# Final layernorm of all rows during the last expert, and that expert's rows normalised in slot tiles and scattered to the output

### What is the reference?

```python
import jax, jax.numpy as jnp

def reference(L0_attn_x, L0_attn_Wq, L0_attn_Wk, L0_attn_Wv, L0_attn_Wo,
              L0_ffn_Wg, L0_ffn_W1, L0_ffn_b1, L0_ffn_W2, L0_ffn_b2):
    def _L0_attn_ref(x, Wq, Wk, Wv, Wo):
        Q = jax.nn.elu(x @ Wq.T) + 1.0
        Kf = jax.nn.elu(x @ Wk.T) + 1.0
        V = x @ Wv.T
        KV_sum = jnp.cumsum(Kf[..., :, None] * V[..., None, :], axis=1)
        K_sum = jnp.cumsum(Kf, axis=1)
        num = jnp.einsum('bsk,bskm->bsm', Q, KV_sum)
        den = jnp.einsum('bsk,bsk->bs', Q, K_sum)[..., None]
        return (num / (den + 1e-06)) @ Wo.T

    def _L0_ffn_ref(x, Wg, W1, b1, W2, b2):      # E = 8 experts, K = 512, H = 1024, F = 4096
        b, s, h = x.shape
        Sm = jnp.swapaxes(jax.nn.softmax(jnp.einsum('bsh,eh->bse', x, Wg), axis=-1), 1, 2)
        G, I = jax.lax.top_k(Sm, K)              # each expert picks 512 of the 2048 tokens
        ex = jnp.take_along_axis(x[:, None, :, :], I[..., None], axis=2)
        h1 = jax.nn.gelu(jnp.einsum('bekh,ehf->bekf', ex, W1) + b1[None, :, None, :])
        out = G[..., None] * (jnp.einsum('bekf,efh->bekh', h1, W2) + b2[None, :, None, :])
        return jnp.zeros_like(x).at[jnp.arange(b)[:, None, None], I].add(out)

    x = L0_attn_x                                # (8, 2048, 1024) float32
    x = _layernorm(x + _L0_attn_ref(x, L0_attn_Wq, L0_attn_Wk, L0_attn_Wv, L0_attn_Wo))
    x = _layernorm(x + _L0_ffn_ref(x, L0_ffn_Wg, L0_ffn_W1, L0_ffn_b1, L0_ffn_W2, L0_ffn_b2))
    return x                                     # _layernorm: (x - mean) / sqrt(var + 1e-5)
```

### What was edited?

The loads of the 16 chunks no longer wait for the last expert's scatter-adds. They wait for those of the expert before it, and every second one for the weight piece whose ring slot it overwrites (the chunks now lie in slots 2 to 9). The chunks are normalised and stored without the last expert's share: twelve in VectorE's order ahead of the evictions of that expert's first half, four between its two halves. The 512 rows that the last expert picked are gathered from x1acc into xsel (in the space of exg and exT0). The eviction of that expert adds xsel to the gated result, statistics are made for each half, and each slot tile is normalised on ScalarE in outsb and written over the rows of the output by an indirect DMA, once all 16 chunk stores have landed.

```diff
--- before.py
+++ after.py
@@ -98,8 +98,10 @@
 
         xn = [outsb[:]] + [two_slots(i).rearrange("p (c d) -> p c d", d=D)
                            for i in (8, 10, 12)]
-        x2 = ring[:, 0:8, :].rearrange("p s f -> p (s f)").bitcast(F32).rearrange(
+        x2 = ring[:, 2:10, :].rearrange("p s f -> p (s f)").bitcast(F32).rearrange(
             "p (c d) -> p c d", d=D)
+        xsel = [t.bitcast(F32).rearrange("p (c d) -> p c d", d=D)
+                for t in (exg[:].rearrange("p s d -> p (s d)"), exT2[0][:])]
         pre_f = two_slots(6)
         wkvq_f = pre_f[:, 0:1536]
         woT_f = pre_f[0:QD, 1536:2560]
@@ -195,6 +197,12 @@
         lnv = sb("lnv", [128, NCH])
         rstd2 = sb("rstd2", [128, NCH])
         shift2 = sb("shift2", [128, NCH])
+        fin = e_sb[:].rearrange("p c e -> p (c e)")
+        fin_st = fin[:, 0:48].rearrange("p (s v) -> p s v", s=NS)
+        fin_mv = fin[:, 48:56].rearrange("p (s v) -> p s v", s=NS)
+        fin_ln = fin[:, 56:60]
+        fin_rstd = fin[:, 60:64]
+        fin_shift = fin[:, 64:68]
 
         bank = [st_.enter_context(nc.psum_tensor(f"bank{i}", [128, 512], F32))
                 for i in range(8)]
...
@@ -310,8 +325,10 @@
                     out=x1acc[512 * g:512 * (g + 1), :].rearrange("(c p) d -> p c d", p=128),
                     in_=xn[g]).then_inc(s_x1st, 16)
 
-            sync.wait_ge(s_gsc, 16 * NS * E)
+            sync.wait_ge(s_gsc, 16 * NS * (E - 1))
             for c in range(NCH):
+                if c % 2 == 0:
+                    sync.wait_ge(s_tffn, piece_done((E - 1) * NPC + 2 + c // 2))
                 sync.dma_start(out=x2[:, c, :],
                                in_=x1acc[128 * c:128 * (c + 1), :]).then_inc(s_x2ld[c], 16)
             for c in range(NCH):
@@ -392,7 +409,22 @@
                     gathers(e + 1)
                 if k == 12 and e + 2 < E:
                     b2load(e + 2)
-            scatter_adds(E - 1)
+            gpsimd.wait_ge(s_ext, NS * E)
+            gpsimd.wait_ge(s_gsc, 16 * NS * (E - 1))
+            for sN in range(NS):
+                gpsimd.indirect_dma_start(
+                    xsel[sN // 2][:, sN % 2, :], None,
+                    x1acc, IOA(idx2[(E - 1) % 2][:, sN:sN + 1], 0),
+                ).then_inc(s_xsel, 16)
+            gpsimd.wait_ge(s_ost, 16 * NCH)
+            for i in range(NS):
+                sN = S_ORDER[1][i]
+                gpsimd.wait_ge(s_fnorm, i + 1)
+                gpsimd.indirect_dma_start(
+                    out_d, IOA(idx2[(E - 1) % 2][:, sN:sN + 1], 0),
+                    outsb[:, sN, :], None,
+                ).then_inc(s_fout, 16)
+            gpsimd.wait_ge(s_fout, 16 * NS)
 
         @block.tensor
         def _(tensor):
@@ -808,10 +840,9 @@
 
             picks(0)
             slots_of(0)
-            for e in range(E):
-                if e + 1 < E:
-                    picks(e + 1)
-                    slots_of(e + 1)
+            for e in range(E - 1):
+                picks(e + 1)
+                slots_of(e + 1)
                 for hh in range(2):
                     for i in range(NS):
                         sN = S_ORDER[hh][i]
@@ -828,14 +859,51 @@
                 vg(vector.bn_stats(half_st[:, c, 6:12], x2[:, c, 512:1024]))
                 vector.bn_aggr(mv[:, c, :], half_st[:, c, :]).then_inc(s_var2, 1)
 
-            stats2(0)
-            for c in range(NCH):
-                if c + 1 < NCH:
-                    stats2(c + 1)
+            def shift_of(c):
                 vector.wait_ge(s_rstd2, c + 1)
                 vector.scalar_tensor_tensor(shift2[:, c:c + 1], mv[:, c, 0:1], -1.0,
                                             rstd2[:, c:c + 1], ALU.mult,
                                             ALU.mult).then_inc(s_shift2, 1)
+
+            def last_half(hh, i):
+                e = E - 1
+                sN = S_ORDER[hh][i]
+                hs = slice(512 * hh, 512 * (hh + 1))
+                vector.wait_ge(s_tffn, out_done(e, hh, i))
+                vector.scalar_tensor_tensor(outsb[:, sN, hs], PS4[sN][:],
+                                            G2[e % 2][:, sN:sN + 1],
+                                            xsel[sN // 2][:, sN % 2, hs],
+                                            ALU.mult, ALU.add).then_inc(s_vffn, 1)
+                vector.wait_ge(s_vffn, e * V_FFN + NS * hh + i + 1)
+                vg(vector.bn_stats(fin_st[:, sN, 6 * hh:6 * hh + 6], outsb[:, sN, hs]))
+
+            EARLY_CH = 12
+            stats2(0)
+            for c in range(EARLY_CH):
+                stats2(c + 1)
+                shift_of(c)
+            vector.wait_ge(s_xsel, 16 * NS)
+            for i in range(NS):
+                last_half(0, i)
+            for c in range(EARLY_CH, NCH):
+                if c + 1 < NCH:
+                    stats2(c + 1)
+                shift_of(c)
+
+            def fin_var(i):
+                sN = S_ORDER[1][i]
+                last_half(1, i)
+                vector.bn_aggr(fin_mv[:, sN, :], fin_st[:, sN, :]).then_inc(s_fvar, 1)
+
+            fin_var(0)
+            for i in range(NS):
+                sN = S_ORDER[1][i]
+                if i + 1 < NS:
+                    fin_var(i + 1)
+                vector.wait_ge(s_frstd, i + 1)
+                vector.scalar_tensor_tensor(fin_shift[:, sN:sN + 1], fin_mv[:, sN, 0:1], -1.0,
+                                            fin_rstd[:, sN:sN + 1], ALU.mult,
+                                            ALU.mult).then_inc(s_fshift, 1)
 
         @block.scalar
         def _(scalar):
@@ -945,6 +1013,23 @@
                 scalar.activation(x2[:, c, :], x2[:, c, :], AF.Identity,
                                   bias=shift2[:, c:c + 1],
                                   scale=rstd2[:, c:c + 1]).then_inc(s_norm2, 1)
+
+            def fin_rstd_of(i):
+                sN = S_ORDER[1][i]
+                scalar.wait_ge(s_fvar, i + 1)
+                scalar.activation(fin_ln[:, sN:sN + 1], fin_mv[:, sN, 1:2], AF.Ln,
+                                  bias=C_EPS).then_inc(s_fln, 1)
+                scalar.wait_ge(s_fln, i + 1)
+                scalar.activation(fin_rstd[:, sN:sN + 1], fin_ln[:, sN:sN + 1], AF.Exp,
+                                  scale=-0.5).then_inc(s_frstd, 1)
+
+            for i in range(NS):
+                sN = S_ORDER[1][i]
+                fin_rstd_of(i)
+                scalar.wait_ge(s_fshift, i + 1)
+                scalar.activation(outsb[:, sN, :], outsb[:, sN, :], AF.Identity,
+                                  bias=fin_shift[:, sN:sN + 1],
+                                  scale=fin_rstd[:, sN:sN + 1]).then_inc(s_fnorm, 1)
 
     return nc
 
```

More of the change, by code:

```diff
@@ L279, in build_program @@
         s_ost = sem("s_ost")
+        s_xsel = sem("s_xsel")
+        s_fvar = sem("s_fvar")
+        s_fln = sem("s_fln")
+        s_frstd = sem("s_frstd")
+        s_fshift = sem("s_fshift")
+        s_fnorm = sem("s_fnorm")
+        s_fout = sem("s_fout")
         s_vself = sem("s_vself")
```

### What does the profiler show before the change?

How to read it: one execution, slowest core, us unless ns; L and a number is a source line. 1 busy time by engine, 2 the same in 40 slices (tenths; PEclk the granted TensorE clock), 3 DMA queues, 4 the chain that set the end, 5 groups by cost and what they waited for, 6 DMA issues and landing times.

```text
span 1221.6 us, 12638 instructions; the slowest of 8 cores (1211.6 to 1221.6 us)
## 1 busy us (share of the span) xinstructions
PE 1023.5 (84%) x4875; PEld 457.7 (37%) x4875; DVE 194.6 (16%) x565; ACT 272.4 (22%) x407; POOL 181.3 (15%) x225
## 2 busy tenths in 40 slices
PE   2767205999999999999999999999999999999600
PEld 0322102444444444444444444444444444444200
DVE  1455671000100010001000100100010000000043
ACT  0333103310241123013301330133013301330044
POOL 0013303200302030103200320032002200200200
PEclk9666557999999999999999999999999999999855
DMA  9677978999999999999999999999999999920289
GB/s 269 200 249 163 225 129 140 173 189 173 174 167 182 171 174 162 189 172 159 163 188 175 145 164 188 167 142 168 187 164 153 173 182 172 164 48 1 36 237 346
DMA packets 38521, 208.30 MB, mean 171 GB/s; under 512 B 4352, under 2 KB 4736, under 8 KB 21568
## 3 DMA queue, kind: packets, MB, share of 16 engines
q0 software_dynamic: 27968, 163.61, 79.4%
q1 hardware_dynamic: 9552, 42.73, 10.4%
q10 hardware_dynamic: 944, 1.17, 0.3%
HBM read 303.98 MB, written 37.75 MB: 280 GB/s over the span
## 4 chain that ended last, share of the span: by engine, by line
PE 81%; DVE 6%; DMA 4%; issue 3%; ACT 3%; POOL 1%; ACTq 1%; DVEq 0%; POOLq 0%; SPq 0%
PE bank L554 37%; PE bank L575 37%; DMA b1f<-b 2%; PE bank L580 2%; DVE sq_scr L733 2%; PE bank L531 1%; ACT ring L945 1%; DMA x1acc<-outsb,idx 1%; DMA ring<-x1acc 1%; ACT exT L916 1%; PE bank L424 1%; PE bank L407 1%; PE bank L486 1%; DVE ring L706 1%; PE bank L488 1%
## 5 line engine op out<-in xcount | busy, mean ns | idle before, releaser
L554 PE MATMUL bank<-exT,ring 128*128 128x512 bf16 x2048 | 454.7, 385 | 13.3 <-ACT exT L916 12.8
L575 PE MATMUL bank<-ring,big 128*128 128x512 bf16 x2048 | 456.5, 379 | 0.0
L554 PEld LDWEIGHTS bank<-exT,ring 128*128 128x128 bf16 x2048 | 201.7, 99 | 260.4 <-issue 28.5
L575 PEld LDWEIGHTS bank<-ring,big 128*128 128x128 bf16 x2048 | 194.8, 98 | 236.2 <-issue 12.7
L927 ACT ACTIVATE big<-bank,b1f 128x512 bf16<-128x512 f32 x256 | 175.9, 688 | 287.2 <-PE bank L554 287.2
L330 POOL DMA_DIRECT2D ring<-w x128 | 73.8, 587 | 470.0 <-PE bank L554 203.5
L821 DVE TENSOR_SCALAR outsb<-bank,G 128x512 f32<-128x512 f32 x64 | 48.0, 751 | 599.6 <-PE bank L580 599.6
L916 ACT ACTIVATE exT<-bank 128x1024 bf16<-128x1024 bf16 x32 | 32.5, 1024 | 455.5 <-PE bank L531 455.5
L354 POOL DMA_INDIRECT x1acc<-outsb,idx x32 | 50.7, 1583 | 107.8 <-DVE outsb L821 99.4
L338 POOL DMA_INDIRECT exg<-x1bf,idx x32 | 33.1, 1035 | 146.3 <-DVE idx L803 139.6
L802 DVE COPY dg<-bank 128x20 f32<-128x20 f32 x8 | 1.4, 179 | 293.3 <-DMA x1acc<-outsb,idx 264.1
(11 more groups left out here) (151 smaller groups left out, 316.5 us busy)
## 6 DMA issues: line engine op xcount, KB each, us to landing
ring<-w POOLq DMA_DIRECT2D x128, 1024.0 KB, 31.4
big<-xT SPq DMA_DIRECT2D x4, 2048.0 KB, 14.4
ring<-x1acc SPq DMA_DIRECT2D x16, 512.0 KB, 14.0
out<-ring SPq DMA_DIRECT2D x16, 512.0 KB, 16.9
ring<-x SPq DMA_DIRECT2D x3, 2048.0 KB, 20.4
x1acc<-ring SPq DMA_DIRECT2D x3, 2048.0 KB, 9.6
x1bf<-ring POOLq DMA_DIRECT2D x3, 1024.0 KB, 12.6
outsb<-x SPq DMA_DIRECT2D x1, 2048.0 KB, 29.3
```

The lines of the kernel that those rows point to most:

```text
L554: mm = tensor.matmul(bank[kk % 2][:], slot[gi % RING][:, kt, 128 * jj:128 * (jj + 1)], exT2[e % 2][:, kt * KSEL:(kt + 1) * KSEL], start=(k ...
L575: mm = tensor.matmul(PS4[sN][:], h1T(8 * q + f)[:, 128 * sN:128 * (sN + 1)], slot[gi % RING][:, f, :], start=(q == 0 and f == 0), stop=False)
```

### What were the times without the change?

| | |
|---|---|
| time, median of 3 executions | 1223.47 us (1222.45 to 1323.64) |
| profiled execution, its own time | 1223.13 us |
| profiled span, slowest core (5) | 1221.6 us |
| spans of the eight cores | 1211.6 to 1221.6 us |
| granted TensorE clock, mean of a core | 0.904 to 0.910 |
| TensorE busy | 1023.5 us (84%) |
| ScalarE busy | 272.4 us (22%) |
| VectorE busy | 194.6 us (16%) |
| GpSimd busy | 181.3 us (15%) |
| chain that ended last | PE 81%, DVE 6%, DMA 4%, issue 3%, ACT 3% |

### Faster or slower?

Faster: a run takes 4.2% less time than it did.

The changed kernel takes 1173.09 us (median of 4 executions) against 1224.72 us for the kernel before, measured again beside it: 51.6 us less, a ratio of 0.9581 with a 95% interval of 0.9562 to 0.9601. One of the four executions of each kernel ran with the cores of a die at a lower clock (1336.82 and 1323.64 us) and is left out of the ratio. The profiled execution has a span of 1170.6 us on its slowest core, which is now core 4.

The account below looks back on a forecast made before the run. TensorE was taken to bound the kernel until its last matmul at about 1149.5, with a serial 72 us tail behind. 1223.5 - 55 = 1168.5, plus 1.5 us for stalls, gave 1170 us, range 1162 to 1181.

Parts of the forecast that it names:

- TensorE will run as before: Last expert's matmuls: with weights already in the ring, TensorE was expected to run as before, beside the moved chunk work.
- Twelve chunks between 1094 and 1113, four between 1121 and 1127: Before the last matmul: ScalarE normalises twelve chunks from about 1094 to 1113, the last four near 1121 to 1127.
- VectorE late, TensorE stalled, its clock falling, final scatters behind late stores: Last expert's evictions held behind late chunk loads: 35 us given back, more added, 1205 us; chance of within 2% 0.04.
- the 1.5 us that the forecast adds for stalls: Last expert: 1.5 us added to 1168.5 for small TensorE stalls on evictions that VectorE reaches late.
- A tail of 17 us: Behind the last matmul at 1149.5: a new tail of 14 to 20 us, say 17, instead of 72.
- 5.5 us were forecast: Last slot tile: eviction 0.8, statistics 0.7, normalisation 1.2, scatter issue 1.6, tiny operations 1.2; together about 5.5 us.
- the landing: Tail, after the last scatter's issue: at most the scatter-add's 12 us, perhaps 6 since nothing is read back.
- the closing: End of the tail, after the last landing: some 2 us.
- 1223.5 - 55: Whole kernel: 1223.5 us less a saving of 55 us, as the tail goes from 72 to 17, giving 1168.5.
- the normalisation of the kernel before: Old tail: all 16 chunks are read back and normalised on ScalarE until 1202.3, then stored.

### Why was the prediction right, and where its terms were off?

**The main cause.** The forecast of 1170 us, with a range of 1162 to 1181, held: the kernel went from 1224.72 to 1173.09 us. The cause is that reading back, normalising and storing all 2048 rows now runs beside the last expert's matmuls and no longer behind them. The time behind the last matmul fell from a median of 69.8 us over the cores to 17.3 us; these 52.4 us cover the 51.6 us measured. With that work alone put back behind TensorE, and every other part of the change kept, the kernel took 1222.47 us, 1.0002 of the kernel before (0.9983 to 1.0021).

**"TensorE will run as before".** On the slowest core it did, and nearly so on the others. The last expert took 115.64 us before and 115.65 us after on the slowest core, although DMA traffic rose from 1 to 343 GB/s and ScalarE's work from 0.74 to 22.65 us in the 30 us from 1090. With the chunk work left out altogether the last expert took the same 115.64 us on the slowest core, and the kernel's ratio was 0.9568 (0.9552 to 0.9584) against 0.9581 (0.9562 to 0.9601) with it. The traffic and the busy engines did not slow TensorE; VectorE's order did hold it up on two cores, as told next.

**"Twelve chunks between 1094 and 1113, four between 1121 and 1127".** On the slowest core ScalarE normalised the twelve from 1097.8 to 1117.5 and the four from 1128.0 to 1133.6. This core was 3.8 us later at the start of the last expert, as it had been since the start of the second (322.2 against 318.5), and that accounts for the twelve. The four came another 3 us late, because VectorE goes on with the chunks only behind all four evictions of the first half, the last of which began at 1124.1. The stores had landed at 1140.2, 13 us ahead of the last matmul, and on the closest core 6.5 us ahead.

**"VectorE late, TensorE stalled, its clock falling, final scatters behind late stores".** This was the way to the other side that the prediction named, at 35 us and more. Its first step happened, and little came of it. On three of the eight cores VectorE reached the first eviction 5.4 to 7.2 us late, behind chunk loads that had begun late. TensorE has 5.6 us to spare there: that is an estimate from core 6, where VectorE was 7.2 us late and TensorE waited 1.64 us, and core 3 (5.7 and 0.16 us) and core 1 (5.4 us and no wait) fit it. The granted clock stayed at 1.00 in the 28 us behind the longest wait, and no scatter waited for a store. The slowest core had no such wait, so the 1.5 us that the forecast adds for stalls measured nothing in its time. The step is sound, but that these were not the slowest cores was luck.

**"A tail of 17 us".** It was 17.3 us, but by terms that were off and cancelled. From the last matmul to the end of the last scatter's issue 5.5 us were forecast and 7.2 measured; ScalarE was still busy with the third tile for 1.1 us (VectorE's order puts the shift of each slot tile behind the statistics of the next), GpSimd took 0.7 us before it began, and its issue took 0.95 us where 1.6 were forecast from the scatter-adds. For the landing 6 to 12 us were forecast from the 11.95 us of the old scatter-adds, and 2.4 us were measured: a single plain write of 128 rows, with the three before it already landed or nearly so, had been priced by four scatter-adds issued together. For the closing 2 us were forecast and 7.7 measured, and that is a mechanism which the forecast missed. GpSimd's queue drains for 7.5 us behind the landing of its last indirect DMA. In the kernel before its drain ran unseen beside the normalisation; in the changed kernel GpSimd finishes last, so it ends the program. With the last four writes given to the sync queue the tail was 8.4 to 8.5 us on every core and the kernel took 1162.00 us.

**The sum.** The term that was mis-sized is the saving of 55 us in "1223.5 - 55": the 72.1 us tail of one profiled core was taken for the saving's base. The eight cores' tails were 68.2 to 72.1 us, and the slowest core had the longest of them, which is part of why it was the slowest. Median against median (69.8 to 17.3) the saving is 52.4 us, which gives 1171 from 1223.5 and is within a microsecond of the 51.6 us that the times show. The prediction also has the normalisation of the kernel before end at 1202.3; that row is the start of ScalarE's closing, and the last normalisation ended at 1204.1. No term rests on it.

**What dropping the scatter-add was worth.** One could take the gain for that of the 19.1 us between the last matmul (1149.5) and the landing of the scatter-adds (1168.7). With the chunks put back behind TensorE and the rest of the change kept, these 19 us were saved and then mostly spent again: four final scatters that may not start before the last chunk store (8.7 us) and the drain (7.5 us). The slot-tile path by itself is worth nothing in the time (1.0002 of the kernel before) and about 1 us in the median tail. It is what makes the overlap possible, since without it the chunks could not be read before the last expert's rows were in them.

### What carries over to other kernels?

If a last pass over all rows waits for the last producer although that producer touches only a part of them, let the pass run on everything else beside the producer and finish the touched rows from on-chip tiles. Price it by the time behind the last matmul, as a median over the cores, and by what must still follow the producer: here one tile's chain of 7 us, one landing and the closing. Look also at which engine will now finish last, because its closing instruction, hidden until then, comes onto the path. And look at every core for an engine whose fixed order puts the new work ahead of what the producer waits for: the slowest core had 2.0 us in hand here, and three others were 5.4 to 7.2 us late.

### What did the runs show of the hardware?

- GpSimd's drain at the end of the program took 7.5 us on every core when it began right behind the landing of an indirect DMA. It took 19 to 21 us where it began while the last four scatter-adds were being issued (kernel before), and 22 to 27 us where it began while the four gathers were being issued (last writes by the sync queue). Whether a plain DMA of GpSimd has the same drain behind it, no run here shows. The sync queue's took 0.007 to 0.13 us.
- An indirect DMA of 128 rows of 4 KB landed 3.3 us after GpSimd's issue began (median of the last four), on an otherwise idle queue. The Trainium skill, page "DMA: Bandwidth & Descriptors", section "Anatomy of one DMA — SWDGE (gpsimd) path", gives a fit of 2.0 us plus the bytes over 436 GB/s, which for these 0.5 MB is an estimate of 3.2 us; the trace agrees. The scatter-adds, which share the queue with the weight loads, took far longer: the 32 of the kernel before had a median of 22.2 us from issue to landing (5.2 to 34.3).
- The last expert has two lengths, 115.6 and 113.9 us. In the profiled execution of the kernel before all eight cores have the long one; of the 32 cores of the four other executions nine have the short one, with and without chunk work. Core 6 of the changed kernel is of the short kind too, with its wait of 1.64 us on top, and two cores are 0.2 and 0.8 us above the long one with short waits of TensorE. Both kinds begin behind a wait of TensorE of 1.6 us for the transposed rows; in the first 25 us of the long kind the granted clock was 0.93, in those of the short kind 1.00:

```profile
1037.64:1063.00 25.36, 25.36 (x110) 11.20 (x111) 0.00 (x0) 8.93 (x13) 7.49 (x6) 0.93 1.02 160
```

```profile
1035.34:1060.00 24.66, 24.66 (x115) 11.22 (x116) 0.00 (x0) 8.94 (x13) 7.50 (x6) 1.00 1.01 170
```

  These are core 4 and core 1 of the changed kernel from the start of the last expert (columns as for the stretches above). The clock moved part of the time between its levels of 1.2 and 2.4 GHz on the one core and stayed at the upper on the other. The experts before have the same two lengths, 117.8 and 119.5 us from the start of one to the start of the next: from the second expert to the last, core 4 of the changed kernel has five of the long kind and core 6 has none, and that is 8.5 of the 9.2 us between their last experts' starts. This is most of why the cores of one execution reach the last matmul up to 13 us apart, and why a difference of 2 or 3 us in the slowest core's time says little about a change in the tail.
